# Turning the edge counts of a graph layer: eight transposes per block, or one sum over the relations and then one transpose

**Profile.** How to read it: one execution, slowest core, us unless ns; L and a number is a source line. 1 busy time by engine, 2 the same in 40 slices (tenths; PEclk the granted TensorE clock), 3 DMA queues, 4 the chain that set the end, 5 groups by cost and what they waited for, 6 DMA issues and landing times.

```text
span 1009.8 us, 14891 instructions
## 1 busy us (share of the span) xinstructions
PE 996.9 (99%) x5320; PEld 840.2 (83%) x5320; DVE 332.9 (33%) x722; ACT 277.5 (27%) x477; POOL 253.4 (25%) x196
## 2 busy tenths in 40 slices
PE   9999999999999999999999999999999999999997
PEld 7777678778888888888888888888988888888886
DVE  6887883631130230220220212202202203112277
ACT  4332552751121221221221222212212212122332
POOL 0000001046413223223132142241231331326730
PEclk9999999999999999999999999999999999999999
DMA  7124547056311411321321231141051041212402
GB/s 258 55 70 123 151 130 248 0 209 184 89 42 43 139 53 42 119 70 42 106 83 42 79 111 36 33 152 40 12 169 41 22 158 42 73 43 73 136 1 102
DMA packets 69005, 91.42 MB, mean 91 GB/s; under 512 B 9396, under 2 KB 35475, under 8 KB 68838
## 3 DMA queue, kind: packets, MB, share of 16 engines
q1 hardware_dynamic: 68966, 90.90, 28.7%
HBM read 75.19 MB, written 15.69 MB: 90 GB/s over the span
## 4 chain that ended last, share of the span: by engine, by line
PE 95%; DVE 2%; ACT 1%; issue 0%; POOL 0%; DVEq 0%; ACTq 0%
PE ps L1152 21%; PE ps L1154 21%; PE ps L1153 21%; PE ps L1372 9%; PE ps L1371 9%; PE ps L1232 6%; PE ps L1199 2%; PE ps L1360 1%; PE ps L1427 1%; PE ps L1426 1%; PE ps L1425 1%; PE ps L1207 1%; PE ps L1176 1%; PE ps L1209 1%; PE ps L1208 1%
## 5 line engine op out<-in xcount | busy, mean ns | idle before, releaser
L456 POOL TENSOR_TENSOR w_lo<-w_raw,w_hi 128x512 fp32r<-128x512 f32 x168 | 216.5, 1293 | 714.4 <-ACT w_hi L531 556.3
L531 ACT CAST w_hi<-w_raw 128x512 fp32r<-128x512 f32 x184 | 114.6, 623 | 459.4 <-PE ps L1154 387.1
L1152 PE MATMUL ps<-w_hi,M_hi 128*128 128x512 f32 (+1 forms) x560 | 220.8, 394 | 0.1
L1154 PE MATMUL ps<-w_lo,M_hi 128*128 128x512 f32 (+1 forms) x560 | 218.7, 391 | 0.0
L1153 PE MATMUL ps<-w_hi,M_lo 128*128 128x512 f32 (+1 forms) x560 | 218.6, 390 | 0.0
L1037 DVE SCALAR_TENSOR_TENSOR u<-ps,scale,u 128x512 f32<-128x512 f32 (+1 forms) x90 | 66.3, 744 | 416.3 <-PE ps L1154 416.3
L1371 PE MATMUL ps<-C_hi,x_hi 128*128 128x320 f32 (+3 forms) x640 | 184.4, 306 | 0.0
L1372 PE MATMUL ps<-C_hi,x_lo 128*128 128x320 f32 (+3 forms) x640 | 184.3, 306 | 0.0
L1152 PE MATMUL ps<-w_hi,M 128*128 128x512 f32 (+1 forms) x360 | 140.3, 390 | 0.0
L1154 PE MATMUL ps<-w_lo,M 128*128 128x512 f32 (+1 forms) x360 | 140.2, 390 | 0.0
L1153 PE MATMUL ps<-w_hi,M 128*128 128x512 f32 (+1 forms) x360 | 140.2, 389 | 0.0
(11 more groups left out here) (166 smaller groups left out, 739.3 us busy)
## 6 DMA issues: line engine op xcount, KB each, us to landing
w_raw<-weights SPq DMA_DIRECT2D x184, 256.0 KB, 2.9
C_dram<-Cst SPq DMA_DIRECT2D x25, 512.0 KB, 6.0
C_hi<-C_dram SPq DMA_DIRECT2D x8, 1600.0 KB, 6.9
z<-b_gate SPq DMA_DIRECT2D x5, 512.0 KB, 9.6
u<-bias SPq DMA_DIRECT2D x5, 512.0 KB, 7.9
xT_raw<-xT SPq DMA_DIRECT2D x8, 312.5 KB, 6.8
u<-x SPq DMA_DIRECT2D x4, 512.0 KB, 5.5
last_raw<-weights SPq DMA_DIRECT2D x8, 256.0 KB, 5.8
```

Source lines behind the costliest of these rows:

```text
L456: pool.tensor_tensor(w_lo[k % RING][:, :], w_raw[k % RING][:, :], w_hi[k % RING][:, :].bitcast(f32), ALU.subtract).then_inc(w_lo_done, 1)
L531: nc.scalar.copy(w_hi[k % RING][:, :], w_raw[k % RING][:, :]).then_inc(w_hi_done, 1)
L1152: mm(o, lhs_hi[:, k, c], w_hi[k % RING][:, :], start=opens, stop=False)
L1154: last = mm(o, lhs_hi[:, k, c], w_lo[k % RING][:, :], start=False, stop=closes_)
```

**Timings so far.**

- time, median of 3 runs: 1012.62 us (1012.36 to 1013.88)
- the profiled execution's own time: 1011.6 us
- its span in the profile: 1009.8 us
- TensorE busy: 996.9 us (99%)
- VectorE busy: 332.9 us (33%)
- ScalarE busy: 277.5 us (27%)
- TensorE's share of the chain that ended last: 95%
- line 1199 (the turns) in that chain: 2%
- granted TensorE clock, mean: 0.998

**Reference program.**

```python
# layer 0: attention over the edges
h = x @ W
al, ar = h @ a[0, :d], h @ a[0, d:]
e = exp(-leaky_relu(al[src] + ar[dst], 0.1))
rowsum = segment_sum(e, src)
x1 = layernorm(x + elu(segment_sum(e[:, None] * h[dst], src) / (rowsum[:, None] + EPS)))
# layer 1: relational, r = 0..7
u = x1 @ root + bias
for r in range(8):
    mask = (edge_type == r)
    sums = segment_sum(x1[src] * mask[:, None], dst)
    cnt = segment_sum(mask, dst)
    u = u + (sums / maximum(cnt, 1)[:, None]) @ weight[r]
z = concatenate([u, x1], axis=1) @ w_gate + b_gate
out = layernorm(x1 + tanh(u) * z + x1 * (1 - z))
```

**Change tried.** For the first four tiles (j = 0 to 3) the order of sum and turn is exchanged. In one window eight matmuls with the identity as the stationary operand sum the eight relations of three source blocks (384 columns) into bank 4, untransposed; ScalarE copies the sum to a new SBUF tile `all_r`; in the next window three 128x128 matmuls with the blocks of `all_r` as stationary turn it, and ScalarE copies the result to `att16` as before. The next two windows do the same with the two source blocks that are left (256 columns). So four windows per tile carry this work in place of five. The fifth tile (j = 4) keeps the old form.

```diff
+    PART_S = (NT + 1) // 2
...
+            all_r = sb("all_r", [P, PART_S * P], f32r, early)
...
-        def turn_blocks(part):
-            return (0, PART_A) if part == 0 else (PART_A, NT)
+        def turn_blocks(j, part):
+            first = PART_S if j < NT - 1 else PART_A
+            return (0, first) if part == 0 else (first, NT)
...
+            def copy_summed(j, part):
+                m0, m1 = turn_blocks(j, part)
+                act.wait_ge(summed, 2 * j + part + 1)
+                nc.scalar.copy(all_r[:, 0:(m1 - m0) * P], bank(4, c=(m1 - m0) * P)).then_inc(summed_read, 1)
+
             def copy_turned(j, part):
-                m0, m1 = turn_blocks(part)
+                m0, m1 = turn_blocks(j, part)
...
                 for j in range(NT - 1):
                     for part in range(2):
-                        if w == PER * (j + 1) + (PART_A - 1 if part == 0 else NT - 1):
+                        if w == PER * (j + 1) + 2 * part:
+                            copy_summed(j, part)
+                        if w == PER * (j + 1) + 2 * part + 1:
                             copy_turned(j, part)
...
-            def turn_counts(j, part, blocks=None):
-                m0, m1 = turn_blocks(part)
+            def sum_counts(j, part):
+                m0, m1 = turn_blocks(j, part)
+                pe.wait_ge(window_copied, PER * (j + 1) + 1)
+                pe.wait_ge(turned_read, 2 * j + part)
+                o = bank(4, c=(m1 - m0) * P).rearrange("p (m n) -> p m n", n=P)
+                for r in range(R):
+                    last = mm(o, ident_r[:, :], Cst[j % 2][:, m0:m1, r, :], start=r == 0, stop=r == R - 1)
+                last.then_inc(summed, 1)
+
+            def turn_sums(j, part):
+                m0, m1 = turn_blocks(j, part)
+                pe.wait_ge(summed_read, 2 * j + part + 1)
+                for m in range(m1 - m0):
+                    last = mm(bank(4, c0=m * P, c=P), all_r[:, m * P:(m + 1) * P], ident_r[:, :], start=True, stop=True)
+                last.then_inc(turned, 1)
+
+            def turn_counts(j, part):
+                m0, m1 = turn_blocks(j, part)
                 pe.wait_ge(window_copied, PER * (j + 1) + 1)
                 if turn_bank(j, part) == 4:
                     pe.wait_ge(turned_read, 2 * j + part)
-                for m in blocks or range(m0, m1):
+                for m in range(m0, m1):
                     for r in range(R):
                         last = mm(bank(turn_bank(j, part), c0=(m - m0) * P, c=P), Cst[j % 2][:, m, r, :], ident_r[:, :],
                                   start=r == 0, stop=r == R - 1)
-                if m == m1 - 1:
-                    last.then_inc(turned, 1)
+                last.then_inc(turned, 1)
...
                 for j in range(NT - 1):
-                    m = w - PER * (j + 1)
-                    if 0 <= m < NT:
-                        turn_counts(j, 0 if m < PART_A else 1, (m,))
+                    for part in range(2):
+                        if w == PER * (j + 1) + 2 * part:
+                            sum_counts(j, part)
+                        if w == PER * (j + 1) + 2 * part + 1:
+                            turn_sums(j, part)
```

More of the change, by code:

```diff
@@ L214, in gat_rgcn_kernel @@
         window_copied = sem("window_copied")
+        summed = sem("summed")
+        summed_read = sem("summed_read")
         turned = sem("turned")
```

**After the run.** Change in run time: -0.3%.

The kernel with the change takes 1009.42 us (median of 6 runs, 1009.07 to 1009.71) where the kernel before took 1012.58 us (6 runs, 1011.83 to 1013.88): 0.997 of it, 95% interval 0.996 to 0.998. The prediction was 1009.2 us. Measured again beside the experiments, the kernel before had medians of 1012.14 us (25 runs) and 1012.26 us (16 runs).

A forecast was written before the change was run, and what follows sets the result against it. It took TensorE to bound three of the four stretches, with VectorE full and ScalarE's copy awaited in the second tile's. Terms -1.8, +0.2, -0.7 and -1.2 us sum to -3.5 us: 1009.2 us, range 1006.8 to 1012.4 us.

The forecast's parts named there:

- third step: Third tile's windows: VectorE has 10.99 us of work in 13, windows with a short turn wait for its one-hots: -0.7 us.
- First tile: Windows of the first tile's turns: product items cover the copy, so all 1.8 us of TensorE's saved work count.
- Second tile: Second tile's windows: TensorE waits 0.81 us for the copy instead, nothing won; 384-column block sticks out about 0.4 us: +0.2 us.
- Fourth tile: Windows of the fourth tile's turns: VectorE has 8.74 us of work in 13; -1.2 us.
- The strongest way to a slower kernel: Sums at 0.23 us per matmul (+1.9 us), eight short turns each awaiting ScalarE's copy (+4.8 us): 1015.8 us; chance of slower 0.08.

**Why the prediction came out right in the sum and missed in its third step.**

**The main cause.** The change makes the kernel 0.3% faster because TensorE, which bounds it where the first and the fourth tile are turned, has less to do there: eight matmuls over three or two blocks at once and then five short ones in place of forty. With the new form in these two tiles alone the kernel took 1009.39 us, with it in all four 1009.42 us, and with it in the second and third alone 1012.21 us beside 1012.14 us before. By the ends of the windows (windows counted from 0; the end is where in the trace a window's last matmul starts) the first tile gained 1.34 us and the fourth 1.28 us.

**First tile, forecast -1.8 us.** The mechanism was right, the size was not: -1.34 us. The old block of eight was priced at 0.95 us, its length right behind a window; here it stands behind a product item and took 0.84 us (five of them 4.2 us, not 4.75 us). The new blocks were priced well: 1.42, 0.28, 0.95 and 0.17 us, 2.82 us beside 2.95 us forecast.

**Second tile, forecast +0.2 us.** As forecast, within 0.2 us: the window ends fall back by 0.4 us in the window with the 384-column sum and win it back by window 24, +0.01 us in all. Behind each short turn TensorE waits for ScalarE's copy of the window, which stands in the chain with 0.70 us, and VectorE is busy all 13.00 us of the stretch before and after; which of the two would be the limit without the other was not tested.

**Third tile, forecast -0.7 us: the step that failed.** It was 0.40 us longer. The step counted VectorE as the only thing that short windows would wait for, and its 0.7 us had no sum behind it. Before each window TensorE's queue loads the window's range into a register. While the tile's counts are stored to DRAM this load took 0.91 to 1.03 us, against 0.30 us otherwise, and in the program the next window's matmuls stand behind it. In the old order it took about as long, 0.84 to 1.03 us, and the blocks of eight matmuls, 0.95 us in each window, covered it (ns, min/median/max):

```profile
L323 PEldq TENSOR_LOAD <-lohi_row x4: 837/953/1032, 119.1 to 126.5; - x4
```

The new order's short turns, three and two matmuls of together 0.39 and 0.28 us, don't cover it. With the store of this tile taken out of both orders the load took 0.30 us, the two windows behind the short turns shrank from 2.20 and 2.32 us to 1.81 and 1.75 us, and the new order won 0.24 us in this stretch in place of losing 0.40. VectorE is the second part: with six of its attention instructions made tiny in both orders the loss fell to 0.02 us. The two act in turn. Without the store the new order had won 0.51 us by the end of window 28, of the 0.55 us that its matmuls save up to there; in window 29, which should have won the other 0.95 us, VectorE's one-hots were awaited, and it took 2.48 us where the old order took 2.38 us.

A third part showed with VectorE light: the three windows behind the turns (29 to 31) took 1.68 to 1.88 us each, though their matmuls need 1.42 us, the loads took 0.30 us and no VectorE work stands in the chain; "issue" time stands ahead of their matmuls. So TensorE's queue spends more on a window than the load alone.

TensorE's work here shrank by 1.5 us (4.75 us to 1.52, 0.39, 1.06 and 0.28 us), and the order lost 0.40 us: 1.9 us to account for. The store gave back 0.64 us of it and VectorE 0.38 us, together some 1.0 us if they add up. With both out together no run was made, so how the rest divides stays open.

The Trainium skill, "DMA: Bandwidth & Descriptors", "Latency and other measured facts", puts a floor of about 600 ns under a `tensor_load`. The measurements here disagree: 0.30 us beside a quiet DMA, and 0.91 to 1.03 us beside this store.

**Fourth tile, forecast -1.2 us.** The size was right: -1.28 us. The reason given for the part that would be lost, VectorE's work, was not: TensorE's matmuls shrank by 1.5 us here as well, and no wait for VectorE stands in windows 33 to 37; the missing part lies in window 37, which took 1.76 us for 1.42 us of matmuls, with "issue" time ahead of them. Its register loads are slow beside their store too (0.93, 1.03 and 0.66 us), but attention products or row sums stand beside those first three turns and cover them, and for the two windows behind those the loads take 0.31 and 0.30 us again. So windows 36 and 37 end 1.71 and 1.76 us after the ones before, where it was 2.38 us. In the chain (start us, us, what) window 36, right behind the short turn of two matmuls, stands without a wait ahead of its own:

```profile
147.68 1.38 PE ps L1259 x10
149.06 0.28 PE ps L1217 x2
149.34 0.05 PE ps L1274 x2
149.39 1.38 PE ps L1259 x10
```

**The strongest way to a slower kernel** (sums at 0.23 us per matmul, and ScalarE late with each copy between sum and turn, +6.7 us) did not come: the 384-column sums went at 0.178 us (0.19 us right behind a window), and no turn waited for its copy in any tile. In the third tile the two copies took 0.48 and 0.37 us and were there long before the next window's counts had ended.

**The sum.** The forecast of -3.5 us (1009.2 us) met a measured -3.16 us (1009.42 us), but part of that is luck. The window ends of the two traces differ by 2.2 us: -1.34 + 0.01 + 0.40 - 1.28. The terms missed by +0.46, -0.19, +1.10 and -0.08 us, 1.3 us too much gain in all. The distance of the medians, whose interval reaches from 2.0 to 4.1 us, happened to lie above 2.2 us, and so near the forecast; against the kernel before's later medians it is 2.7 to 2.8 us.

**What to carry to other kernels.**

Price a change to one engine stage by stage, and by what each stage would wait for next: the same edit was worth 1.3 us in two stages and nothing or less in two others. Ask of a block that is to shrink what it covers: here the forty matmuls covered a copy in one stage, and a register load and VectorE's work in another, and hardly any of it stood as a wait in the profile of before. When a loop reads its bounds from memory into an engine's register, look at how long that load takes while a large store runs.

**What the runs showed of the hardware that was not expected.**

- A register load from SBUF on TensorE's or VectorE's queue took 0.30 us, and mostly 0.84 to 1.03 us while 2.6 MB of counts were written to DRAM at close to full DMA share. Taking the store away took the slowness away in both queues.
- The same eight matmuls of 128 columns took 0.84 us behind a product item and 0.95 us right behind a window's counts, and the new blocks of eight, three and two took some 0.1 us more there as well. That this is the block's first weight load, which the 2-column matmul on zeros ahead of it is too short to cover, would fit but was not tested.
- The start of an execution, up to the end of the first window, varied between 45.07 and 46.29 us from trace to trace, 1.2 us beside an effect of 2 to 3 us. Distances between window ends, counted from a fixed window, repeated far better: four pairs of kernels gave -1.34 to -1.37 us for the first tile. The medians could not resolve that.
